# Full-width TensorE products rewritten as pairs of 64 output partitions, and a batch loop written out

**Profiler page.** The page is one execution under the profiler, slowest core; times in us unless marked ns, Lnnn a source line. Parts: engine busy times, 40 slices in busy tenths (PEclk is TensorE's granted clock), DMA queues, the critical chain, the costliest instruction groups (busy, mean ns, idle before and its releaser), DMA issues.

```text
span 354.4 us, 6584 instructions
## 1 busy us (share of the span) xinstructions
PE 335.2 (95%) x2098; PEld 199.3 (56%) x2098; DVE 263.9 (74%) x462; ACT 193.4 (55%) x383; POOL 194.4 (55%) x161
## 2 busy tenths in 40 slices
PE   6989999999999999999999999989999998999995
PEld 6867543344334444454434454433345577999995
DVE  1466865796899799669799948979983678564864
ACT  2355564656747567545674745656767453445331
POOL 9215879484984985978598595745454500000000
PEclk9999999999999999999999999999999999999999
DMA  8999449924173353416407323450722500000100
GB/s 251 227 312 353 112 98 232 206 36 127 30 23 61 99 18 31 138 6 22 133 21 23 66 91 13 16 154 2 26 91 9 20 0 3 0 2 3 28 0 28
DMA packets 15083, 27.53 MB, mean 78 GB/s; under 512 B 4070, under 2 KB 10662, under 8 KB 14832
## 3 DMA queue, kind: packets, MB, share of 16 engines
q1 hardware_dynamic: 15056, 27.19, 40.7%
HBM read 17.99 MB, written 0.46 MB: 52 GB/s over the span
## 4 chain that ended last, share of the span: by engine, by line
PE 71%; DVE 16%; DMA 5%; issue 4%; ACT 1%; SPq 1%; DVEq 0%; ACTq 0%
PE bank L1100 19%; PE bank L1230 10%; PE bank L1075 8%; DVE mx_part L727 8%; PE bank L1201 8%; PE bank L1231 7%; PE bank L1215 5%; DMA W<-in_wq 5%; PE bank L1119 4%; DVE G L753 3%; PE bank L1041 2%; PE bank L1109 1%; PE bank L1063 1%; PE bank L1087 1%; PE bank L1013 1%
## 5 line engine op out<-in xcount | busy, mean ns | idle before, releaser
L420 POOL TENSOR_TENSOR G<-G 125x448 f32<-125x448 f32 x96 | 121.3, 1287 | 67.0 <-ACT G L617 67.0
L617 ACT ACTIVATE G<-bank 125x448 f32<-125x448 f32 x192 | 100.2, 544 | 79.4 <-PE bank L1231 77.0
L727 DVE TENSOR_REDUCE mx_part<-bank 128x1 f32<-128x500 f32 x168 | 105.6, 670 | 35.7 <-PE bank L1075 35.7
L1100 PE MATMUL bank<-G,V 125*64 125x448 f32 x384 | 82.8, 552 | 0.0
L1230 PE MATMUL bank<-Q_hi,K_both 128*125 128x448 f16 (+1 forms) x192 | 70.8, 369 | 1.6 <-ACT Q_lo L477 0.9
L1231 PE MATMUL bank<-Q_lo,K_hi 128*125 128x448 f16 (+1 forms) x192 | 67.7, 353 | 0.0
L1075 PE MATMUL bank<-K_both,Q_hi 128*128 128x500 f16 x168 | 59.7, 377 | 7.6 <-DVE mx_part L727 7.4
L753 DVE TENSOR_TENSOR G<-G 125x448 f32<-125x448 f32 x64 | 59.2, 945 | 4.7 <-ACT G L617 4.7
L1230 PEld LDWEIGHTS bank<-Q_hi,K_both 128*125 128x125 f16 x192 | 26.0, 136 | 39.0 <-issue 22.7
L1100 PEld LDWEIGHTS bank<-G,V 125*64 125x64 f32 x384 | 23.2, 136 | 35.3 <-issue 21.9
L1201 PE MATMUL bank<-kv,W 128*128 128x224 f16 x384 | 39.3, 259 | 0.0
(11 more groups left out here) (118 smaller groups left out, 347.9 us busy)
## 6 DMA issues: line engine op xcount, KB each, us to landing
G<-in_w_exp SPq DMA_DIRECT2D x8, 768.0 KB, 5.9
V<-roped SPq DMA_DIRECT2D x8, 336.0 KB
W<-in_wq SPq DMA_DIRECT2D x4, 512.0 KB, 16.3
W<-in_wo SPq DMA_DIRECT2D x1, 2048.0 KB, 10.0
kv<-in_ctx SPq DMA_DIRECT2D x1, 1680.0 KB
recip<-recip_row SPq DMA_DIRECT2D x14, 112.0 KB, 7.9
W<-in_kcq SPq DMA_DIRECT2D x1, 1536.0 KB, 13.0
K_hi<-K_both SPq DMA_DIRECT2D x8, 187.5 KB, 6.0
```

The costliest lines, as they stand in the source:

```text
L420: nc.gpsimd.tensor_tensor(to, a, Pr[:, (2 * t + j) % RING, :], ALU.add).then_inc(pool_added, 1)
L617: nc.scalar.activation(Pr[:, k % RING, :], ST[k % 3][0:KP, 0:HALF], ACT.Exp, scale=1.0 / QS)\
L727: nc.vector.tensor_reduce(mx_part[:, r, q:q + 1], MX[(c + i) % 2][:, 0:MXC], X_AXIS, ALU.max).then_inc(mx_read, 1)
L1100: last = nc.tensor.matmul(PV[64 * j:64 * j + 64, 0:HALF], V[c % 2][:, t, :], Pr[:, (2 * t + j) % RING, :], start=(t == 0), stop=(t == KT_N ...
```

**Timings so far.**

| what | value |
|---|---|
| time, median of three | 357.47 us |
| the profiled execution's own time | 356.23 us |
| its span, first to last instruction | 354.4 us |
| TensorE products, busy share of the span | 335.2 us (95%), 2098 records |
| TensorE weight loads | 199.3 us (56%), overlapping the products |
| VectorE busy | 263.9 us (74%) |
| ScalarE busy | 193.4 us (55%) |
| GpSimd busy | 194.4 us (55%) |
| granted TensorE clock, mean | 0.999 |
| chain that ended last, share of TensorE | 71% |

**Reference program.**

```python
kv_rope = kv_c * cos[None] + _rotate_half(kv_c) * sin[None]        # 8 x 1500 x 64
q_r = einsum('bshq,hqr->bhsr', q_big, W_qr)                        # 16 heads, 56 queries
k_r = einsum('bld,hdr->bhlr', kv_rope, W_kr)
scores = einsum('bhsr,bhlr->bhsl', q_r, k_r)
attn = softmax(scores, axis=-1)
ctx_c = einsum('bhsl,bld->bhsd', attn, kv_rope)
ctx_lat = einsum('bhsd,hkd->bshk', ctx_c, w_kc_kv)
x = x + ctx_lat.reshape(b, s, H * K) @ Wo.T
x = x + ffn(layernorm(x))
```

**Change tried.** Four kinds of product that wrote up to 128 output partitions are written as two products, one for output partitions 0 to 63 and one for the rest, with the same moving operand and half of the stationary one each: the scores (125 = 64 + 61), the row maxima from batch 1 on (those of batch 0 stay whole), the key transposes and the projection (112 = 64 + 48). For the scores the two high halves come first and the two low halves after them. Semaphores are raised on the last product of each set. The loop over batches 2 to 5 becomes straight code on every engine, with constant addresses.

```diff
+COLUMN_TILES = [(0, 64), (64, 128)]
...
-        def batches(eng, body):
-            body(0, 0)
-            body(0, 1)
-            with eng.Fori(0, 2) as n:
-                body(n, 2)
-                body(n, 3)
-            body(0, 6)
-            body(0, 7)
+        def batches(body):
+            for c in range(BATCH):
+                body(0, c)
...
                     to = AUX[t // 6][:, :].bitcast(F16)[:, 128 * (t % 6):128 * (t % 6) + KP]
-                    last = nc.tensor.transpose(to, K_split[:, t, :], ident16[0:KP, 0:KP])
+                    for lo, hi in COLUMN_TILES:
+                        last = nc.tensor.transpose(to[lo:hi], K_split[:, t, lo:hi], ident16[0:KP, 0:KP])
...
-                nc.tensor.matmul(MX[(c + i) % 2][:, 0:MXC], Q_hi[:, bass.ds(b * ROWS + 128 * r, 128)],
-                                 K_both[c % 2][:, 4 * q:4 * q + 4, :].rearrange("p t k -> p (t k)"),
-                                 start=True, stop=True).then_inc(mx_made, 1)
+                for lo, hi in ([(0, 128)] if of is not None else COLUMN_TILES):
+                    last = nc.tensor.matmul(MX[(c + i) % 2][lo:hi, 0:MXC], Q_hi[:, bass.ds(b * ROWS + 128 * r + lo, hi - lo)],
+                                            K_both[c % 2][:, 4 * q:4 * q + 4, :].rearrange("p t k -> p (t k)"),
+                                            start=True, stop=True)
+                last.then_inc(mx_made, 1)
...
-                    last = nc.tensor.matmul(AUX[1][0:TP, 0:DM], ctxT[:, p, :], VF[:, p, :], start=(p == 0), stop=(p == PAIRS - 1))
+                    for lo, hi in ((0, 64), (64, TP)):
+                        last = nc.tensor.matmul(AUX[1][lo:hi, 0:DM], ctxT[:, p, lo:hi], VF[:, p, :],
+                                                start=(p == 0), stop=(p == PAIRS - 1))
...
-                    nc.tensor.matmul(ST[k % 3][0:KP, 0:HALF], K_both[c % 2][:, t, :], Q_hi[:, rows], start=True, stop=False)
-                    nc.tensor.matmul(ST[k % 3][0:KP, 0:HALF], K_hi1[c % 2][:, t, :], Q_lo[:, rows], start=False, stop=True)\
-                        .then_inc(st_made, 1)
+                    for lo, hi in ((0, 64), (64, KP)):
+                        nc.tensor.matmul(ST[k % 3][lo:hi, 0:HALF], K_both[c % 2][:, t, lo:hi], Q_hi[:, rows], start=True, stop=False)
+                    for lo, hi in ((0, 64), (64, KP)):
+                        last = nc.tensor.matmul(ST[k % 3][lo:hi, 0:HALF], K_hi1[c % 2][:, t, lo:hi], Q_lo[:, rows],
+                                                start=False, stop=True)
+                    last.then_inc(st_made, 1)
```

More of the change, by code:

```diff
@@ L355, in body @@
                     normaliser(n, c - 1)
-            batches(sp, body)
+            batches(body)
             for g, tiles in ((0, (0, 1)), (1, (2,)), (1, (3,))):
@@ L468, in body @@
                         add(n, c, i, j)
-            batches(pool, body)
+            batches(body)
         @block.scalar
@@ L639, in body @@
                             gate_exp(0)
-            batches(act, body)
+            batches(body)
             save_ctx(0, 7)
@@ L923, in body @@
                 merge(n, c)
-            batches(dve, body)
+            batches(body)
             gate_order(0)
@@ L1269, in body @@
                         m_row(n, c + 1, AUX)
-            batches(pe, body)
+            batches(body)
             pv(0, 7, KT_N - 2)
```

**Effect.** Change in run time: -1.4%.

| what | before | after |
|---|---|---|
| time, median | 356.94 us (4 runs, 356.15 to 357.47) | 352.07 us (4 runs, 350.62 to 352.51) |
| span of the profiled execution | 354.4 us | 348.5 us |
| TensorE products, busy | 335.2 us, 2098 records | 321.9 us, 2789 records |
| VectorE busy | 263.9 us | 264.5 us |
| GpSimd busy | 194.4 us | 195.3 us |

The ratio is 0.9859, with a 95% interval of 0.9828 to 0.989: faster by 1.4%, which is clear of the noise, though a small change. TensorE is 13 us less busy, but the profiled execution ends only 5.9 us sooner and the median falls by 4.9.

A forecast was written before the change was run, and what follows sets the result against it. TensorE was taken to bound the eight batches, busy 31.21 of 32 us. The terms -12 + 2.7 + 3.4 - 0.5, about -6.5 us, led to 351.0 us, range 343 to 360.

The forecast's parts named there:

- Pairs run side by side and cost what a whole product costs: Scores on TensorE: two products of 64 output partitions run at the same time, so a pair costs what it costs now.
- The switch of form: Around P*V on TensorE: 0.10 us lost before and 0.15 more within; 0.25 us off each of 48 groups, 12 us.
- Twice the instructions: On TensorE: some 530 pairs of scores and maxima at 5 ns each, 2.7 us; key transposes, limited by issue, 3.4 us.
- What TensorE gains goes almost wholly into the end: In the eight batches: TensorE sets the pace, so its gain or loss per batch reaches the end until another engine binds.
- A faster TensorE meets VectorE more often: At VectorE's maxima: TensorE meets them more often, which may take back a part; no size given.
- The way to the other side: f16 pairs overlap less well than f32 pairs: 40 ns for each of 530 pairs, 21 us, 370 us; slower 0.22.
- The written-out loop: Writing the batches out saves perhaps 0.5 us at the loop's turns.

**Why the prediction was right, and which of its terms were not.**

The main cause: TensorE loses time whenever it goes from products of more than 64 output partitions to pairs of 64 and back, and the change removed nearly all such switches around the 48 groups of P\*V. It is not the change between f16 and f32 products that costs: after the change f16 pairs still go over into the f32 pairs of P\*V, at the plain 0.19 or 0.21 us, and maxima put back into the whole form pay between f16 products alone. Per group the trace shows 0.10 us less ahead of it, 0.15 less within it and 0.05 less at the first score behind it. With the maxima alone put back into the whole form the kernel took 364.3 us, slower than before the change (356.6 beside it), at 0.22 us for each of 116 visits to the other form; with the loop written out alone it took 356.6 us. More than half of the saving was given back, mainly because VectorE's program has about 8 us of other work at each turn of a batch, which TensorE now outruns (7.7 us of waits there, 2.2 before): with the merge and the layer norm statistics moved behind the first reductions the pairs took 345.1 us and whole products 355.6, a distance of 10.5 us instead of the 4.9 of the change itself. The rest of the 14 us or so that the pairs save is in the waits that are left, 9.2 us with pairs against 6.3, and in the part behind the batches.

- **Pairs run side by side and cost what a whole product costs: right.** A pair of 448 columns starts 0.19 us before the next, like the whole product before. The Trainium skill, page "TensorEngine Tiling (Array Packing)", section Key Properties, says that different tiles can load weights and multiply in parallel. The trace agrees: the projection at the end, 8 f32 products of 256 columns, takes 3.46 us as 16 whole records and 3.60 as 32 half ones, not twice as long (before, then after):

```profile
299.99 3.62 PE L1119 MATMUL bank<-VF,ctxT 128*112 128x256 f32 x16
```

```profile
293.92 3.67 PE L1117 MATMUL bank<-VF,ctxT 128*64 128x256 f32 x32
```

  One whole record there costs 0.216 us, so one of 448 columns 0.38; the 8 of a P\*V group would take 3.0 us in a row, and they take 1.50.
- **The switch of form costs 0.25 us a group, 12 us in all: right in kind, a little small.** The term left out the slower first score: 0.30 us for most groups, less where the row sums or the one-partition products of the maxima follow. By kind of transition: 47 ways in at 0.10, 33 groups shorter by 0.15 and 14 by 0.05, 58 first scores at 0.05 and 7 sets of row sums at 0.10 make 4.7 + 5.7 + 2.9 + 0.7 = 14.0 us. The Trainium skill, page "TensorEngine Tiling (Array Packing)", section Key Properties, says that changing the tiling mode drains TensorE. The trace agrees that the change costs time, with 0.10 us on the way in, and 0.10 to 0.15 plus 0.02 to 0.05 on the way out.
- **Twice the instructions cost 2.7 us for scores and maxima and 3.4 us for transposes: wrong.** They cost nothing that shows. Twelve half transposes stood 0.33 us ahead of P\*V where six whole ones stood 0.43; the 0.10 is the switch, and the doubled count does not show. The 0.49 us that the term started from is how long the records of six transposes last together, not the 0.33 that they cost. Only the projection in one piece at the end lost: 3.60 us against 3.46.
- **What TensorE gains goes almost wholly into the end: wrong.** About 14 us were gained and 5.9 came through, although no engine was busier than TensorE: VectorE was busy for 76% of the span, but its order of work made TensorE wait.
- **A faster TensorE meets VectorE more often, "which may take back a part": right, but without a price, and this was the largest term against the gain.** Waits for reductions rose from 7.4 to 13.5 us, 6.1 us. The clock behind the longest of them, 2.84 us, stood at half for 3.4 us, and the distances there (1.58 us for four products that take 0.80, 2.16 for a group that takes 1.50) cost 1.4 us. The feed-forward part after the batches, untouched but for the projection, is 1.0 us longer, by two waits of 1.44 and 0.51 us where 1.12 and 0.15 were, and by the projection's 0.14; why those two waits grew is not shown.
- **The sum was met by errors that cancel.** Foreseen: -12 + 2.7 + 3.4 - 0.5, which adds up to -6.4 and was put at about -6.5 us. The rows give -14 + 6.1 + 1.4 + 1.0 = -5.5, and the span fell by 5.9. The forecast of 351.0 us came within 1.1 us of the measured 352.07, and that closeness is luck: 6.1 us of instruction cost that was not there stood in for 6.1 us of waits that had no term.
- **The way to the other side, f16 pairs that overlap less than f32 pairs: did not happen.** It was priced at 40 ns for each pair. From 56 to 292 us, 165 of the 186 distances from a high score pair to its low one are 0.19 us, 20 are 0.21 or 0.22, and one falls into the half clock. The written-out loop was priced at 0.5 us and gave 0.05 (356.59 against 356.64 us), nothing that can be told from the noise.

My own first theory of what gave the gain back, the length of VectorE's reductions, fell: with reductions of 250 columns instead of 500 (half the keys left out of the maxima), whole products took 348.3 us and pairs 344.7, and 9.2 us of waits were left with pairs against 1.6. What took back the gain of the pairs was the place of the work in VectorE's order. The length of the reductions does cost time, but about as much in either form: both gained 7 to 8 us.

**What to carry to other kernels.**

When small products in pairs stand among products of full width, count the switches between the two forms, not the columns: each visit cost 0.2 to 0.3 us here, and writing the full-width neighbours in the same form cost nothing. Before trusting the gain, read what the other engines do just where the faster engine will arrive sooner, above all fixed blocks of work between two stages; moving a 1.1 us operation and the layer norm's statistics behind the first reductions brought more (7.0 us) on top of the change than the change itself did (4.9), and next to nothing (0.7) without it. Check a sum term by term even when its total comes out.

**What the hardware showed that was not expected.**

- Twice the instructions, with half the output partitions each, left the distance between starts at 0.19 and 0.21 us to the hundredth, and twelve transposes in pairs took no longer than six whole ones.
- A weight load of 64 columns is no cheaper than one of 128: means of 109 ns for 64 (and 61) columns f16, 136 for 125 and 98 for 128, by these groups of the page (the first of the kernel before, the others after; line, operation, shapes, count, busy us, mean ns):

```profile
L1230 PEld LDWEIGHTS bank<-Q_hi,K_both 128*125 128x125 f16 x192 | 26.0, 136 | 39.0 <-issue 22.7
```

```profile
L1200 PEld LDWEIGHTS bank<-kv,W 128*128 128x128 f16 x384 | 36.6, 98 | 1.9 <-issue 1.8
...
L1230 PEld LDWEIGHTS bank<-Q_hi,K_both 128*64 128x64 f16 (+1 forms) x384 | 21.6, 109 | 21.5 <-issue 6.1
```

  The Trainium skill, page "TensorEngine Tiling (Array Packing)", section Restrictions, says that column tiling switches Fast Weight Load off. That the 128 columns of the experts load sooner than 64 agrees with it; that the 125 columns of a whole product are slower than both is not told by it, and no run here shows why. The slower loads cost no time that shows: the pairs start as close together as the whole products did.
- After a wait of 2.84 us between two products the next ones ran at half clock; after waits up to 1.64 us in the same kernel they did not. With VectorE's moves one wait of 1.75 us, at 15 us, was followed by a mean clock of 0.66 over 5 us; TensorE had been busy for 3.0 of the 5 us before.
